# Projection stages of a two-layer transformer kernel: query tiles split by half of the heads' dimensions, LayerNorm two batches ahead, stores and loads merged

**Profile.** How to read it: one execution, slowest core, us unless ns; L and a number is a source line. 1 busy time by engine, 2 the same in 40 slices (tenths; PEclk the granted TensorE clock), 3 DMA queues, 4 the chain that set the end, 5 groups by cost and what they waited for, 6 DMA issues and landing times. The chain is left out here.

```text
span 3011.9 us, 51244 instructions
## 1 busy us (share of the span) xinstructions
PE 2394.3 (79%) x16627; PEld 1602.8 (53%) x16656; DVE 1561.2 (52%) x1977; ACT 1273.8 (42%) x2309; POOL 778.2 (26%) x1029
## 2 busy tenths in 40 slices
PE   6758888888887699998847545479699699999971
PEld 4421222222223377775635434357577599999971
DVE  2548888888884433326737601043243355555544
ACT  1326888888883244333410034312344343443420
POOL 1330000000000222222320000000372266656646
PEclk9778999999999799998868767796699799999985
DMA  3441111111112100001258576623020222222214
GB/s 136 116 144 44 58 59 59 59 59 59 59 59 88 43 1 0 0 20 34 60 95 106 66 107 109 108 95 147 31 77 35 84 74 72 76 76 73 73 54 146
DMA packets 150650, 215.47 MB, mean 72 GB/s; under 512 B 27592, under 2 KB 108520, under 8 KB 145896
## 3 DMA queue, kind: packets, MB, share of 16 engines
q1 hardware_dynamic: 144384, 197.01, 25.6%
q0 software_dynamic: 6144, 16.79, 1.8%
HBM read 123.40 MB, written 89.52 MB: 71 GB/s over the span
## 5 line engine op out<-in xcount | busy, mean ns | idle before, releaser
L1158 DVE TENSOR_REDUCE att_top<-att_ps_m 128x2 f32<-128x1024 f32 x512 | 602.9, 1220 | 110.6 <-PE att_ps_m L997 110.6
L1132 ACT ACTIVATE att_prob<-att_ps_s 128x512 f32<-128x512 f32 x1024 | 528.6, 603 | 106.7 <-PE att_ps_s L1013 106.6
L1013 PE MATMUL att_ps_s<-att_qx,att_kx 51*128 51x512 bf16 x1024 | 293.1, 381 | 79.7 <-ACT att_prob L1132 79.6
L2166 POOL TENSOR_TENSOR exp_hid_low<-exp_hid,exp_hid_high 128x256 fp32r<-128x256 f32 x320 | 242.6, 778 | 208.1 <-DVE exp_hid_high L2203 208.1
L1024 PE MATMUL att_ps_o<-att_prob,att_v 128*32 128x512 f32 x2048 | 273.6, 606 | 0.1
L2203 DVE CAST exp_hid_high<-exp_hid 128x256 fp32r<-128x256 f32 x320 | 189.9, 610 | 96.5 <-ACT exp_hid L2136 95.4
L997 PE MATMUL att_ps_m<-att_kx,att_qx 48*128 48x512 bf16 x1024 | 201.1, 389 | 24.1 <-DMA att_v<-v_rows 17.1
L1013 PEld LDWEIGHTS att_ps_s<-att_qx,att_kx 51*128 51x128 bf16 x1024 | 78.7, 94 | 244.7 <-ACT att_prob L1132 210.8
L125 PE MATMUL exp_ps_h<-exp_x_low,exp_w_high 128*128 128x256 f32 x640 | 183.1, 286 | 0.0
L126 PE MATMUL exp_ps_h<-exp_x_high,exp_w_low 128*128 128x256 f32 x640 | 183.0, 286 | 0.0
L127 PE MATMUL exp_ps_h<-exp_x_high,exp_w_high 128*128 128x256 f32 x640 | 182.9, 286 | 0.0
(11 more groups left out here) (276 smaller groups left out, 5359.3 us busy)
## 6 DMA issues: line engine op xcount, KB each, us to landing
o_rows<-att_o SPq DMA_DIRECT2D x96, 256.0 KB, 2.1
q_parts<-prj_parts SPq DMA_DIRECT2D x144, 128.0 KB, 1.9
exp_w<-in_exp_w SPq DMA_DIRECT2D x16, 1024.0 KB
att_qx<-q_parts SPq DMA_DIRECT2D x128, 96.0 KB
max_qx<-q_parts SPq DMA_DIRECT2D x48, 256.0 KB
att_qx<-q_parts SPq DMA_DIRECT2D x48, 256.0 KB
expert_rows<-row_zero SPq DMA_DIRECT2D x42, 256.0 KB, 3.1
exp_rows<-expert_rows SPq DMA_DIRECT2D x42, 256.0 KB
```

The lines of the kernel that those rows point to most:

```text
L1013: pe.matmul(ps_s[bank(kt, i)][:, :], kx[u][lo:lo + ROWS_S, kt * P:(kt + 1) * P], qx[u][lo:lo + ROWS_S, jj, :], start=True, stop=True).then ...
L1132: act.activation(prob[:, kt % 2, HEADS[h], :], ps_s[bank(kt, h)][:, :], ACT.Exp, scale=SCALE).then_inc(s_prob, 1)
L1158: dve.tensor_reduce(top[w][:, :, m:m + 1], ps_m[m % RING][:, :, :], AX.X, ALU.max).then_inc(s_top, 1)
L2166: pool.tensor_tensor(hid2[v][1][:, f, :], hid[f % KEEP][:, :], hid2[v][0][:, f, :].bitcast(FP32), ALU.subtract).then_inc(s_hid_low, 1)
```

**Old kernel.**

| | before |
|---|---|
| median of 3 runs | 3014.72 us (3005.55 to 3018.57) |
| the profiled execution | 3013.69 us, span 3011.9 us |
| busy PE / DVE / ACT / POOL | 2394.3 / 1561.2 / 1273.8 / 778.2 us |
| hardware DMA queue | 144384 packets, 197.01 MB, 25.6% of 16 engines |
| DMA issues per batch in `load_operands` | 12 (6 of 256 KB, 6 of 64 KB) |
| L439 (inverse lengths spread over rows, layer 1) on PE | 192 matmul records, 27.5 us |

**Computes.**

```python
h = layernorm(x) * (1 + scale) + shift
Q = (h @ Wq.T).reshape(b, s, H, D)     # layer 0: 32 heads of 8; layer 1: 16 heads of 16
K = (h @ Wk.T).reshape(b, s, KVH, D)   # layer 0: 8 heads; layer 1: 4 heads
V = (h @ Wv.T).reshape(b, s, KVH, D)
Q, K = apply_rope(Q, cos, sin), apply_rope(K, cos, sin)   # x*cos + rotate_half(x)*sin
# layer 1 only:
Q = Q / norm(Q) * qk_temp ; K = K / norm(K)
scores = einsum('bqhd,bkhd->bhqk', Q, K)   # layer 1: window of 32 keys
out = softmax(scores) @ V
```

**Patch.** The weights of the queries are reordered, so that tile 0 holds the first half of every head's dimensions and tile 1 the second half. Both tiles are made in one two-bank accumulator and rotated by two wide products and two adds; the split into parts, the squares and the scaling by the inverse length are 1024 columns wide, and the inverse lengths are spread over rows once for both tiles. LayerNorm gets two buffers and runs two batches ahead. A part that occurs in several pairs is stored by one transfer with a broadcast source in layer 0, and the three parts by one transfer in layer 1. The pairs are reordered, and `load_operands` loads the rows of equal query part by one transfer from a source that is broadcast 3 times, 2 times and once; the key rows of each run come in one transfer. That makes 6 transfers where there were 12, with the same bytes. The loads of layer 0's attention keep their shape. Reindexed semaphores, the orders of the other engines and the tables are left out below.

```diff
 AHEAD = 2
-PAIRS6 = [(0, 0), (0, 1), (1, 0), (1, 1), (0, 2), (2, 0)]
+PAIRS6 = [(0, 0), (0, 1), (0, 2), (1, 0), (1, 1), (2, 0)]
+RUNS = [(0, 3), (3, 5), (5, 6)]
 class Layer:
-        ROT = 3
-        SLOTS6 = 2 * ROT
+        RING = 2
...
-        rot = [sb(pre + f"rot{m}", [P, S]) for m in range(SLOTS6)]
-        rot_sin = [sb(pre + f"rot_sin{t}", [P, S]) for t in range(ROT)]
-        rest = [sb(pre + f"rest{t}", [P, S]) for t in range(ROT)]
-        parts = [sb(pre + f"parts{m}", [P, PARTS, S], BF16) for m in range(SLOTS6)]
+        QSTORES, KSTORES = (1, 1) if unit else (5, 3)
+        shape = [[P, DT, S], [KV, S]]
+        rot = [[sb(pre + f"rot_{x}{u}", shape[t]) for t, x in enumerate("qk")] for u in range(2)]
+        rot_sin = [sb(pre + f"rot_sin_{x}", shape[t]) for t, x in enumerate("qk")]
+        rest = [sb(pre + f"rest_{x}", shape[t]) for t, x in enumerate("qk")]
+        parts = [[sb(pre + f"parts_{x}{u}", [shape[t][0], PARTS] + shape[t][1:], BF16) for t, x in enumerate("qk")]
+                 for u in range(2)]
...
-        norm = Norm(k, pre + "ln", sb, ps, L.n, SA, CA)
+            HEADS = [L.H, L.G]
+            ROWS_T = [P, KV]
+            head_of = [sb(pre + f"head_of_{x}", [P, L.H if x == "q" else P // L.HD]) for x in "qk"]
+            temp = sb(pre + "temp", [P, 1])
+            sq = [sb(pre + f"sq_{x}", shape[t]) for t, x in enumerate("qk")]
+            length = [sb(pre + f"len_{x}", [P, QT * HEADS[t]]) for t, x in enumerate("qk")]
+            inv = [sb(pre + f"inv_{x}", [P, QT * HEADS[t]]) for t, x in enumerate("qk")]
+            inv_rows = [sb(pre + f"inv_rows_{x}", [P, QT * ROWS_T[t]]) for t, x in enumerate("qk")]
+            ps_n = [ps(pre + f"ps_n_{x}", [P, S]) for x in "qk"]
+            s_sq, s_sum, s_len, s_inv, s_wide, s_over, s_unit = (k.sem(pre + n) for n in (
+                "sq", "sum", "len", "inv", "inv_rows", "over_rows", "unit"))
+        norm = Norm(k, pre + "ln", sb, ps, L.n, SA, CA, RING)
...
-                def store(b, u, t):
-                    m = ROT * u + t
-                    sp.wait_ge(s_p3, ROT * b + t + 1)
-                    if not unit:
-                        for r, (qp, kp) in enumerate(L.pairs):
-                            rows_r = slice(r * L.HD, (r + 1) * L.HD)
-                            if t < DT:
-                                sp.dma_start(qs[ds(DT * b + t, 1), rows_r, :, :].rearrange("o d g n -> (o d g) n"),
-                                             parts[m][:, qp, :]).then_inc(s_out[m], 16)
-                            else:
-                                sp.dma_start(ks[ds(b, 1), rows_r, :, :].rearrange("o d g n -> (o d g) n"),
-                                             parts[m][0:KV, kp, :]).then_inc(s_out[m], 16)
-                    elif t < DT:
-                        for p in range(PARTS):
-                            heads = slice(t * L.H // DT, (t + 1) * L.H // DT)
-                            sp.dma_start(qs[ds(b, 1), p, :, heads, :].rearrange("o d j n -> (o d) j n"),
-                                         parts[m][:, p, :]).then_inc(s_out[m], 16)
-                    else:
-                        for p in range(PARTS):
-                            sp.dma_start(ks[ds(b, 1), p, :, :, :].rearrange("o d g n -> (o d g) n"),
-                                         parts[m][0:KV, p, :]).then_inc(s_out[m], 16)
-                def one(b, u):
-                    for t in range(ROT):
-                        store(b, u, t)
+                def store_q(b, u):
+                    sp.wait_ge(s_p3, 2 * b + 1)
+                    src, done = parts[u][0], s_out[u][0]
+                    if unit:
+                        sp.dma_start(qs[ds(b, 1), :, :, :, :].rearrange("o p (t d) h n -> (o d h) (p t) n", t=DT),
+                                     src[:, :, :, :].rearrange("r p t n -> r (p t) n")).then_inc(done, 16)
+                        return
+                    to = qs[ds(b, 1), :, :, :].rearrange("o (r t d) h n -> t (o d h) r n", t=DT, d=L.HD // DT)
+                    for part, (lo, hi) in enumerate(RUNS):
+                        if hi - lo == 1:
+                            sp.dma_start(qs[ds(b, 1), lo * L.HD:hi * L.HD, :, :].rearrange("o (t d) h n -> (o d h) t n", t=DT),
+                                         src[:, part, :, :]).then_inc(done, 16)
+                            continue
+                        for t in range(DT):
+                            one = src[:, part, t, :].rearrange("p (o n) -> p o n", o=1).broadcast_to([P, hi - lo, S])
+                            sp.dma_start(to[t, :, lo:hi, :], one).then_inc(done, 16)
+                def store_k(b, u):
+                    sp.wait_ge(s_p3, 2 * b + 2)
+                    src, done = parts[u][1], s_out[u][1]
+                    if unit:
+                        sp.dma_start(ks[ds(b, 1), :, :, :, :].rearrange("o p d g n -> (o d g) p n"),
+                                     src[:, :, :]).then_inc(done, 16)
+                        return
+                    for lo, hi in RUNS:
+                        sp.dma_start(ks[ds(b, 1), lo * L.HD:hi * L.HD, :, :].rearrange("o (r d) g n -> (o d g) r n", d=L.HD),
+                                     src[:, 0:hi - lo, :]).then_inc(done, 16)
+                def one(b, u, _):
+                    store_q(b, u)
                     sp.wait_ge(s_vpad, b + 1)
                     sp.dma_start(vs[ds(L.G * b, L.G), :, :].rearrange("g p n -> p g n"),
                                  vpad[u][:, :, :, :].rearrange("p g q n -> p g (q n)")).then_inc(s_vout[u], 16)
+                    store_k(b, u)
...
+                def product_q(b, u):
+                    pe.wait_ge(norm.s_h, b + 1)
+                    wait(pe, s_xread, 2 * b - 1)
+                    for t in range(DT):
+                        for c in range(DT):
+                            mm = pe.matmul(ps_x[0][:, t, :], wq[:, c, t * P:(t + 1) * P], h[:, u, c, :],
+                                           start=(c == 0), stop=(c == DT - 1))
+                    mm.then_inc(s_x, 1)
+                def product_kv(b, u):
+                    wait(pe, s_xread, 2 * b)
                     for c in range(DT):
-                        lhs = w[:, c, t * P:(t + 1) * P] if t < DT else w[:, c, :]
-                        mm = pe.matmul(dst[0:cols, :], lhs, h[:, u, c, :], start=(c == 0), stop=(c == DT - 1))
-                    return mm
+                        mm = pe.matmul(ps_x[1][:, :], wkv[:, c, :], h[:, u, c, :], start=(c == 0), stop=(c == DT - 1))
+                    mm.then_inc(s_x, 1)
...
+                def one(b, u, _):
+                    if exists(b):
+                        product_q(b, u)
+                    if exists(b + 2):
+                        norm.pe_mean(pe, b + 2, u)
+                    if unit and exists(b - 1):
+                        over_rows(b - 1, 0)
+                    if exists(b + 1):
+                        norm.pe_spread(pe, b + 1, 1 - u)
+                    if exists(b - 1):
+                        turn_v(b - 1)
+                        if unit:
+                            head_sums(b - 1, 1)
+                    if exists(b):
+                        product_kv(b, u)
+                        if unit:
+                            head_sums(b, 0)
+                    if unit and exists(b - 1):
+                        over_rows(b - 1, 1)
+                    if exists(b + 2):
+                        norm.pe_var(pe, b + 2, u)
...
+                def turn_q(b, u):
+                    n = 2 * b
                     dve.wait_ge(s_x, n + 1)
-                    wait(dve, s_rest, n - 5)
-                    dve.tensor_tensor(rot[m][0:r, :], ps_x[t][0:r, :], cos[t // DT][0:r, :], ALU.mult)
-                    dve.tensor_tensor(rot_sin[t][0:half, :], ps_x[t][half:r, :], sin[t // DT][half:r, :], ALU.mult)
-                    dve.tensor_tensor(rot_sin[t][half:r, :], ps_x[t][0:half, :], sin[t // DT][0:half, :],
+                    wait(dve, s_rest, n - 3)
+                    dve.tensor_tensor(rot[u][0][:, :, :], ps_x[0][:, :, :], over_tiles(cos[0][:, :]), ALU.mult)
+                    dve.tensor_tensor(rot_sin[0][:, :, :], ps_x[0][:, :, :], over_tiles(sin[0][:, :]),
                                       ALU.mult).then_inc(s_xread, 1)
-                def add(n, b, t, m):
-                    dve.wait_ge(s_xread, n + 1)
-                    r = rows[t]
-                    dve.tensor_tensor(rot[m][0:r, :], rot[m][0:r, :], rot_sin[t][0:r, :], ALU.add).then_inc(s_rot, 1)
+                def add_q(b, u):
+                    dve.wait_ge(s_xread, 2 * b + 1)
+                    dve.tensor_tensor(rot[u][0][:, 0, :], rot[u][0][:, 0, :], rot_sin[0][:, 1, :], ALU.subtract)
+                    dve.tensor_tensor(rot[u][0][:, 1, :], rot[u][0][:, 1, :], rot_sin[0][:, 0, :],
+                                      ALU.add).then_inc(s_rot, 1)
...
+                def to_unit(b, u, t):
+                    dve.wait_ge(s_over, 2 * b + t + 1)
```

(278 more changed lines are left out.)

111 lines of the change are left out of this document (45 added, 66 removed).

**After the run.** Change in run time: +4.5%.

The changed kernel takes 3149.97 us (median of 4 runs, 3134.19 to 3158.12) where the kernel before takes 3014.98 us (4 runs). The ratio is 1.0446, 95% interval 1.0399 to 1.0494: it is 4.5% slower, and outside the predicted range. The profiled execution spans 3146.2 us, 134.3 us more than before.

The account below looks back on a forecast made before the run. The first projection was taken as bound by a chain of waits, the second by TensorE, layer 1's maxima and attention by loads on few DMA engines: 3015 - 66 + 60 = 3009 us, range 2930 to 3070.

Parts of the forecast that it names:

- The gain of the projections: Both projections: 48 us off the first (8 x 6) and 18 us off the second, 66 us together.
- The second projection: Bound by TensorE, 152.6 of 180 us busy; losing a third of the spreading's 27.5 us and some idle time, 18 us off.
- the time from one batch to the next: First projection: product, four wide and two narrow vector operations and shift recur, about 12 us, 14 with TensorE's work, from 19.7.
- its product of 3.6 us: First projection: the matrix product's term, 3.6 us, in the recurring sum of about 12 us per batch.
- That few engines would do the loads: Layer 1's query loads: 3 and 2 copies dealt to 3 and 2 engines, two carrying 256 + 256 + 40 KB; all 16 sharing, chance 0.12.
- the price of such a load: Layer 1's loads: 25 GB/s per engine makes 22 us per batch, costing about 22 us in the maxima, 38 us in the attention.
- The strongest way to slower: Layer 1's loads: one engine alone reaches only 20 GB/s, a load takes 28 us, kernel ends at 3070 us; slower overall 0.34.

**Why the prediction was wrong.**

**The main cause.** The change merges the six query loads of a batch of layer 1 into transfers whose source begins with a dimension of 3 and of 2 copies. These run on about 3 and 2 of the 16 DMA engines. With only the loads put back to twelve, the kernel took 2947.47 us, 0.982 of the kernel before it; with only the loads changed, the old kernel took 3212.06 us where it had taken 3006.55. The two stages that use the loads grew from 186.1 to 285.6 us and from 257.1 to 366.1 us; the projections shrank by 68 us. With the other stages the kernel is 135 us slower: 3150 us, where 3009 us and at most 3070 had been predicted.

**The gain of the projections** was put at 48 + 18 = 66 us, and it was 54.4 + 13.6 = 68 us. The second projection gave 4 us less than expected, the first 6 more. In the first, the time from one batch to the next was expected at 12 us, or 14 with TensorE's own work, and was 11.3 to 13.2 us. One term of that sum was read from the wrong amount of work: its product of 3.6 us is four matmuls at a granted clock of 0.54, one tile of queries, and the changed kernel makes two tiles, eight matmuls, which took 3.7 us at full clock and 5.4 us at 0.68. That the sum came near is in part luck.

**That few engines would do the loads** was assumed before any row showed it, and held. In the changed kernel 3.0 engines were at work in the middle of a load of the maxima, and in one load of the attention, from 8 us after its issue on, two chains of packets carried 529 and 522 KB and a third 276 KB, where the assumption gives 552, 552 and 296 KB for the whole load. A run in which the copies were replaced by distinct rows (wrong queries, but the same bytes), with the leading dimension of 3 and 2 kept, stayed slow at 3136.58 us. A run with such rows in one outer dimension of 48 and 32 ended at 2912.94 us. The small store behind a load shows the count: its packets ran at once on thirteen engines and late on three.

**The step that failed** is the price of such a load. The prediction let each engine move 25 GB/s, the rate of the kernel's very first load, made that 22 us per batch, and from it put about 22 us on the maxima and 38 us on the attention, without showing how: these two terms were the author's estimate, and no run shows them. The loads came every 34 us in the maxima, where they had come every 19 to 22 us, and the stages cost 99.5 and 109.0 us. The two stages' cost was mis-sized by 148 us, which is the whole error: 3009 + 148 = 3157 us, against 3150 measured. Two things were missing from it.

First, two of the three engines ran at half the rate. In the middle of a load 3.0 engines moved 55 GB/s together, 18 each on average: one took 0.61 us for a packet of 16 KB (27 GB/s), the two others about 1.25 us (13 GB/s). With nothing changed but the rows that the transfers fill (the 3 copies in partitions 32 to 79 instead of 0 to 47), 2.9 engines moved 75 GB/s, 26 each; the interval fell from 34 to 27.4 us and the kernel to 3057.48 us. Both of the slow two took about 1.25 us for a packet until 1552.3 us and 0.61 us from 1552.9 us on. Which two of the three shares these were, and what they have in common, no run shows: the records do not name the engine of a packet.

Second, the prediction let loads follow each other without a gap. In the profile after, the small store of the shifts takes 13.5 us (median) to land behind the long shares instead of 1.8 us, and SyncE issues no load before it has landed. With the load issued ahead of that wait, two loads took 58.5 us instead of 68, and the stage of the maxima was 34 us shorter; the kernel took 3123.07 us. The strongest way to slower that was named (20 GB/s for each engine, 28 us per load, 3070 us) came nearer, but it too had the loads back to back.

**What stays open.** In the run with other rows a load still took 27.4 us where 552 KB (565,000 bytes) at 26 GB/s are 22 us. In one of its intervals the first packet starts 1.6 us after the issue, and the next load is issued 1.2 us after the last packet, when the wait for the store has ended. In the first 6 us of data all six transfers of the load are under way, and packets of 16 KB take up to 2.3 us instead of 0.61. No run had both edits. Of the attention's 109.0 us, the run with other rows took 49 us off. The rest was not split; only its waits were read (for the values 184.7 us, where it was 87.9).

**What to carry to other kernels.**

When transfers are merged, look at the first dimension of the source: six query transfers of 256 KB with 16 outer rows (2947.47 us) were faster than one of 3 x 16, one of 2 x 16 and one of 16 rows with the same bytes (3149.97 us), and 48, 32 and 16 rows in one dimension each (2912.94 us) were faster than both. Look at the rows they fill as well: moving them alone took 92 us off (3057.48 us). Halving the count of issues from 12 to 6 did not help by itself. Whether the last gain (the two stages at 175.4 and 227.8 us, where twelve loads gave 185.9 and 256.0) comes from fewer issues or from more partitions to a transfer was not separated. Here a load on three engines also delayed the small store behind it, from 1.8 to 13.5 us, so follow the small transfers too, and ask which wait stands on them. Gains of one stage are best judged with its own span: here 68 us of gain were hidden under 208 us of loss.

**What the hardware showed that had not been expected.**

- The rate of a DMA engine here depended on the partitions that the transfers fill. With three shares in partitions 32 to 79, 2.9 engines moved 26 GB/s each. With three shares in partitions 0 to 47, one packet of 16 KB took 0.61 us on one engine (27 GB/s) and 1.25 us on the two others (13 GB/s each), as if that pair moved together what one engine can.
- The DMA's share can be read as a count of engines. At share 0.92 and 107 GB/s nearly all engines were at work and moved 7 GB/s each, in transfers into 16 partitions; at 0.19 and 55 GB/s three worked. A low share was here the sign of the bottleneck: thirteen engines had nothing to do while TensorE waited for the other three.
- A store of 48 KB landed after 13.5 us (median) where it had taken 1.8 us, because the last of its packets waited for one busy engine (in the store issued at 1549.78 us 39 of 48 packets started by 1551.2 us, the last three at 1563.8 us), with the DMA's mean share at 0.21 instead of 0.74 in the stage of the maxima (windows of 1480 to 1750 us after and 1545 to 1715 us before).
